# Storing a two-row block row by row in a streaming row-gain kernel

## The diff under test

Each of the two rows of a block is stored by a DMA of its own, 16 KB per partition and 2 MB in all, issued when that row has been scaled. The semaphore of a slot's stores then counts 32 for a block instead of 16, and the waits on it are adapted. The loads stay as they are.

```diff
                 for s in range(SLOTS):
-                    sp.wait_ge(x_stored[s], r * 16)
+                    sp.wait_ge(x_stored[s], r * (16 * R))
                     load(r * SLOTS + s, s)
             for s in range(TAIL):
-                sp.wait_ge(x_stored[s], ROUNDS * 16)
+                sp.wait_ge(x_stored[s], ROUNDS * (16 * R))
...
-            def store(b, s):
-                act.dma_start(out_blocks[b], x[s][:]).then_inc(x_stored[s], 16)
+            def store(b, s, j):
+                c = slice(j * D, (j + 1) * D)
+                act.dma_start(out_blocks[b][:, c], x[s][:, c]).then_inc(x_stored[s], 16)
...
-                act.wait_ge(scaled, first + R)
-                store(b, s)
+                for j in range(R):
+                    act.wait_ge(scaled, first + j + 1)
+                    store(b, s, j)
...
             for s in range(SLOTS):
-                act.wait_ge(x_stored[s], (ROUNDS + (1 if s < TAIL else 0)) * 16)
+                act.wait_ge(x_stored[s], (ROUNDS + (1 if s < TAIL else 0)) * (16 * R))
```

## The computation

```python
xa = X @ alphas
val = X * xa[:, None]
return val + bias + X
```

## Baseline

| What | Value |
|---|---|
| Time, median of 3 runs (lowest to highest) | 1250.51 us (1250.31 to 1250.52) |
| Time of the profiled execution, and its span | 1250.3 us, 1248.5 us |
| VectorE busy | 1128.2 us (90%) |
| VectorE: dot product of one row, scaling of one row | 4424 ns, 4475 ns |
| VectorE idle ahead of dot products, most of it until a load landed | 101.5 us |
| Loads: 64 of 4 MB, from issue to landing (median) | 25.9 us |
| Last load issued; its first dot product starts | 1186.20 us, 1212.82 us |
| Last store issued | 1230.54 us |

### Its profile

How to read it: one execution, slowest core, us unless ns; L and a number is a source line. 1 busy time by engine, 2 the same in 40 slices (tenths; PEclk the granted TensorE clock), 3 DMA queues, 4 the chain that set the end, 5 groups by cost and what they waited for, 6 DMA issues and landing times.

```text
span 1248.5 us, 1348 instructions
## 1 busy us (share of the span) xinstructions
PE 27.6 (2%) x32; PEld 10.5 (1%) x32; DVE 1128.2 (90%) x385; ACT 31.9 (3%) x137; POOL 0.2 (0%) x4
## 2 busy tenths in 40 slices
PE   8000000000000000000000000000000000000000
PEld 3000000000000000000000000000000000000000
DVE  1999999999999898988989889898898998988984
ACT  1000000000000000000000000000000000000000
POOL 0000000000000000000000000000000000000000
DMA  9999999999999999999999999999999999999998
GB/s 403 404 418 428 431 436 430 436 433 434 434 430 436 433 435 429 435 435 433 435 430 434 435 431 436 430 435 434 433 436 429 435 435 433 435 429 436 433 435 387
DMA packets 18438, 536.93 MB, mean 430 GB/s; under 512 B 2050, under 2 KB 2050, under 8 KB 2050
## 3 DMA queue, kind: packets, MB, share of 16 engines
q1 hardware_dynamic: 9216, 268.44, 50.0%
q10 hardware_dynamic: 9220, 268.47, 49.9%
HBM read 268.47 MB, written 268.44 MB: 430 GB/s over the span
## 4 chain that ended last, share of the span: by engine, by line
another core or an unknown queue 62%; DVE 16%; issue 10%; DMA 6%; PE 2%; SPq 1%; DVEq 0%; ACTq 0%
DVE products L98 9%; DVE x L106 7%; DMA out_y<-x 4%; DMA x<-in_r_X 2%; SPq L63 1%; PE bias_all L83 1%; PE bias_all L89 1%; DVEq L28 0%; DMA x<-in_L_rec_alphas 0%; SPq L69 0%; DVEq L96 0%; DVEq L132 0%; ACTq L146 0%
## 5 line engine op out<-in xcount | busy, mean ns | idle before, releaser
L98 DVE SCALAR_TENSOR_TENSOR products<-x,alphas_all 128x4096 f32<-128x4096 f32 x128 | 566.2, 4424 | 101.5 <-DMA x<-in_r_X 73.8
L106 DVE SCALAR_TENSOR_TENSOR x<-x,gain,bias_all 128x4096 f32<-128x4096 f32 x128 | 567.5, 4475 | 0.0
L143 ACT ACTIVATE gain<-dot 128x1 f32<-128x1 f32 x128 | 26.0, 203 | 1178.2 <-DVE products L98 1178.2
L83 PE MATMUL bias_all<-x,ones 1*128 1x512 f32 x16 | 14.0, 1064 | 3.2 <-DMA x<-in_L_rec_alphas 3.2
L89 PE MATMUL bias_all<-x,ones 1*128 1x512 f32 x16 | 13.9, 1056 | 0.0
L98 DVE DVE_READ_ACCUMULATOR products<-x,alphas_all 128x1 f32 x128 | 10.5, 82 | 0.0
L89 PEld LDWEIGHTS bias_all<-x,ones 1*128 1x128 f32 x16 | 5.3, 332 | 8.3 <-issue 7.8
L83 PEld LDWEIGHTS bias_all<-x,ones 1*128 1x128 f32 x16 | 5.1, 328 | 10.5 <-issue 10.5
L153 ACT COPY alphas_all<-bias_all 128x512 f32<-128x512 f32 x8 | 4.7, 585 | 10.3 <-PE bias_all L83 10.3
L153 ACT ACT_TABLE_LOAD x1 | 1.3, 1283 | 1.6 <-PEq L179 1.6
L109 DVE MEMSET ones<- 1x128 f32 x1 | 0.2, 165 | 0.8 <-PEq L179 0.8
## 6 DMA issues: line engine op xcount, KB each, us to landing
x<-in_r_X SPq DMA_DIRECT2D x64, 4096.0 KB, 25.9
out_y<-x ACTq DMA_DIRECT2D x64, 4096.0 KB, 52.4
x<-in_L_rec_alphas ACTq DMA_DIRECT2D x1, 16.0 KB
x<-in_L_rec_bias ACTq DMA_DIRECT2D x1, 16.0 KB
```

Source lines behind the costliest of these rows:

```text
L83: nc.tensor.matmul(bias_all[:, c], ones[:], alphas_row[:, c], start=True, stop=True).then_inc(alphas_spread, 1)
L98: nc.vector.scalar_tensor_tensor(products[:], x[s][:, j * D:(j + 1) * D], 1.0, alphas_all[:], ALU.mult, ALU.mult, accum_out=dot[:, k:k + 1 ...
L106: nc.vector.scalar_tensor_tensor(row, row, gain[:, k:k + 1], bias_all[:], ALU.mult, ALU.add).then_inc(scaled, 1)
L143: nc.scalar.activation(gain[:, k:k + 1], dot[:, k:k + 1], ACT.Copy, bias=1.0).then_inc(gain_ready, 1)
```

## Timing with the edit

Run time went up by 7.1%.

| | before | with the change |
|---|---|---|
| Time, median (lowest to highest) | 1250.51 us (1250.29 to 1252.74), 5 runs | 1339.31 us (1337.11 to 1342.2), 5 runs |
| Ratio, 95% interval | | 1.0712 (1.07 to 1.0723) |
| Profiled execution, span | 1248.5 us | 1340.4 us |

The kernel is 7.1% slower. VectorE's own work is the same (1128.6 us busy); its dot products now wait longer for loads, 188.6 in place of 101.5 us. The row of the page: line, engine and operation, shape and count, then busy us and mean ns, then the idle time before it.

What follows compares the result with a forecast made beforehand. The prediction took the DMA engines to bound the kernel throughout. It added 1.9 us for packets to 1250.5 us and took off 0.3 us gained at the start: 1252.1 us, between 1248.4 and 1256.0 us.

Steps and rivals of the forecast that it cites:

- The DMA engines bound the kernel: Whole run: DMA engines busy nine tenths or more in 39 of 40 slices; 536.93 MB at 430 GB/s fill the span.
- Its need per block: VectorE in each block: needs about 17.9 us, against about 19.5 us for the two 4 MB transfers, so it only waits for loads.
- In the middle the sooner store is worth nothing: Middle: a store issued about 4.4 us sooner only queues sooner; the load awaiting the slot waits for the same bytes; no gain.
- At the end nothing changes: Before the last store engines are at 0.99 with older stores; the drain carries bytes there in both kernels; no gain.
- At the start 0.3 us are gained: Start: first store issued at 39.7 instead of 44.14 us, while loads alone run slower than the later mixture; 0.3 us gained.
- The added packets cost 1.9 us: Store queue: 9220 packets become about 18436, 576 more for each of 16 engines; cost taken as 1.9 us.
- The bound itself: Packet price limit: 436 against 433 GB/s, 0.6% (7.5 us) over 1152 packets, gives 6.5 ns each, 3.7 us for 576.
- the half that was taken: Half of the added packets' 3.7 us limit, 1.9 us, entered the forecast as their cost.
- The way to the other side: Added packets and completions cost more, say 10 ns: 576 add 5.8 us, 1256.0 us; slower by over 0.2% had chance 0.35.

## Looking back

### Why the prediction was wrong

It forecast 1252.1 us and no change that counts; the kernel took 1339.31 us, 7.1% more than the 1250.51 us before.

**The main cause.** Cutting only the stores gave the two queues packets of unlike length, 32 KB for loads and 16 KB for stores, and the DMA engines serve the two queues packet by packet in turn (1213 ns for a load packet, then 611 ns for a store packet, in a stretch of one engine near the end that was followed packet by packet). When the loads were cut by rows as well, with the stores left as in the change, the kernel took 1253.93 us: 85 of the 88.8 us were gone, though there were twice as many DMAs and packets as before the change. When loads and stores kept their unlike packets but went through one queue, without turns, it took 1261.79 us. When only the loads were cut, so that the stores had the longer packets, it took 1289.86 us in one execution, now with late loads.

**How the time is lost.** Load packets in turn with store packets half as long give a load two thirds of an engine; loads land 20.4 us after their issue, where it had been 25.9 us. Stores are left over, engines drop out of step, and packets that took 1213 and 611 ns grow: by 39.4 us per engine in the whole run, against 3.4 us before. One engine falls behind the others, until its share of a block's stores is complete 65 us after the first landing, where the other fifteen need 6 us. A slot's next load waits for all sixteen, so the other fifteen run out of work: the engines' share falls to 0.96 and the rate to 396 GB/s from 600 us on, and in the last 15 us one engine works alone at 24 to 27 GB/s. These steps are read from the trace in this order; that each brings about the next is argued, not shown. Why packets grow when the engines are out of step, and why it is one engine that falls behind, no run settled.

The Trainium skill, "DMA: Bandwidth & Descriptors", section "Queues, rings and completion order", says that each DMA engine goes round the queues that have work for it and changes only between packets, and that such a packet typically holds about 9 to 17 descriptors. The turns agree with the trace; their size does not: in the stretch followed the engine changed after each recorded packet, one partition's 16 or 32 KB, though a load has only eight of them on an engine.

Point by point:

- *The DMA engines bound the kernel.* Right, and it is why the loss shows in full: VectorE, busy 1128.6 us, waited 188.6 us in place of 101.5 us. Its need per block was put a little high, at 17.9 us: 1128.2 us for 64 blocks are 17.6 us, which changes nothing.
- *In the middle the sooner store is worth nothing, since the same bytes are moved.* This is the step that failed. It took the engines' 433 GB/s as given, whatever packets stand in the two queues. It had even counted the shorter store packets, but as half of the new ones; in the trace all 16384 packets that carry rows to HBM have 16 KB, against 32 KB of every load packet. The bytes were the same, but the rate was 423 GB/s from 100 to 600 us and 396 GB/s from 600 to 1300 us, 12 and 60 us of loss.
- *At the end nothing changes.* Failed with it: the sixteen engines no longer ended together, and the end cost 22 us more than before.
- *At the start 0.3 us are gained.* The right sign, too small: the first 100 us moved 417 in place of 409 GB/s, 2 us. With both row stores issued late they moved 403 GB/s in one execution, so the gain came with the early issue.
- *The added packets cost 1.9 us.* Right in kind. Two 16 KB packets follow each other at 607 ns each, one of 32 KB at 1209 ns, so a cut costs 5 ns where about 3.3 ns were assumed; 576 of them make 2.9 us. The bound itself was worked out slightly low: 433 against 436 GB/s is 0.7% and not 0.6%, 8.6 us, which gives at most 7.5 ns for a packet, 4.3 us for the 576, and 2.2 us for the half that was taken.
- *The way to the other side was a higher price of each packet, 1256.0 us.* The side was right, the way was not: with 18432 more packets than before, in both queues, the kernel took 1253.93 us.

With only the stores cut, the early issue of the first row went with more loss rather than less: with both row stores issued late the kernel took 1315.13 us in one execution, 24 us less than the change.

### What to carry to other kernels

When loads and stores share the DMA engines from two queues and both are saturated, cut both or neither: what one packet holds in a partition's row decides each queue's share, and a change on one side moves the balance of the whole stream. A share of DMA time near 1.00 does not say that the rate is safe; look at the spread of a DMA's sixteen landings, since whatever waits for a DMA waits for its slowest engine. In this kernel a DMA was better cut along its rows than along its partitions: the partition cut of both sides took 1641.82 us (one execution), the row cut of both sides 1253.93 us.

### What the runs showed of the hardware that was not expected

- In the stretch of one engine that was followed, turns are taken packet by packet, 32 KB against 16 KB, with no regard to bytes: 1213 ns for a load packet, then 611 ns for a store packet.
- Sixteen engines that run in step (all landings of a store within about 2 us, packets at 1213 ns) move 433 GB/s for a whole millisecond. Out of step, 264 of the 16386 packets of 16 KB took 1.2 us or more, twice their shortest time, and one engine's lag grew over some 600 us and then stayed: a block's last store landing came 21 us after its first at block 5, 62 us at block 25 and 65 to 67 us from block 27 to block 59.
- DMAs of 64 partitions ran at half rate: 205 GB/s with loads alone, where loads of 128 partitions had 403 GB/s.
